# Splitting gate, cross and routing weights on GpSimd, with the up weights last

## The diff under test

GpSimd makes the high parts of the cross weights (in three pieces: keys, values, queries) and of the gate weights, each followed by its low part, and splits the routing weights. The splits of the up weights move behind these, and five of their six chunks behind the normalisation scale of lane 1. TensorE waits for the pieces of the cross weights where it first reads them. ScalarE and VectorE keep the order of the rest.

```diff
+        CROSS = [slice(STACK, 2 * STACK), slice(2 * STACK, 2 * STACK + D), slice(0, STACK)]
...
-            def cross_weights_lo():
-                pool.wait_ge(wx_hi, 1)
-                pool.tensor_tensor(WXL[:, :], xat[:, 0:2 * STACK + D], WXH[:, :].bitcast(F32),
-                                   ALU.subtract).then_inc(wx_lo, 1)
+            def cross_weights(i):
+                w = CROSS[i]
+                pool.wait_ge(ld_xat, 16)
+                pool.tensor_copy(WXH[:, w], xat[:, w]).then_inc(wx_hi, 1)
+                pool.wait_ge(wx_hi, i + 1)
+                pool.tensor_tensor(WXL[:, w], xat[:, w], WXH[:, w].bitcast(F32), ALU.subtract).then_inc(wx_lo, 1)
+            def gate_split_hi(c):
+                a, b = CHUNKS[c]
+                pool.wait_ge(ld_raw[0], 16)
+                pool.tensor_copy(GATE[0][:, a:b, :], raw_gate[:, a:b, :]).then_inc(gate_hi, 1)
+            def routing_weights():
...
             residual_bias(1, 0)
+            cross_weights(0)
             low_biases()
-            cross_weights_lo()
-            for c in range(0, 5):
+            cross_weights(1)
+            cross_weights(2)
+            for c in range(0, 4):
+                gate_split_hi(c)
                 gate_split_lo(c)
-            for c in range(0, 3):
-                up_split_hi(c)
+            gate_split_hi(4)
+            norm_scale(0, 1)
+            gate_split_lo(4)
+            residual_bias(0, 1)
+            gate_split_hi(5)
+            gate_split_lo(5)
+            routing_weights()
+            up_split_hi(0)
             up_split_lo(0)
-            up_split_lo(1)
-            for c in range(3, 6):
-                up_split_hi(c)
-            norm_scale(0, 1)
-            for c in range(2, 5):
-                up_split_lo(c)
-            residual_bias(0, 1)
-            up_split_lo(5)
-            gate_split_lo(5)
             residual_bias(1, 1)
             norm_scale(1, 1)
+            for c in range(1, 6):
+                up_split_hi(c)
+                up_split_lo(c)
...
-            cross_weights_hi()
             features(1)
...
             features(3)
-            for c in range(0, 4):
-                gate_split_hi(c)
             features(4)
...
             scores_out(0, 0)
-            gate_split_hi(4)
             keys_block(0, 0)
...
             scores_out(1, 1)
-            gate_split_hi(5)
             queries_hi(1)
...
             features(5)
-            routing_weights()
             features(6)
...
                 pe.wait_ge(bo_ok, 1)
+                pe.wait_ge(wx_lo, 2)
...
                     pe.wait_ge(v_ok, 2)
+                    pe.wait_ge(wx_lo, 3)
```

More of the change, by code:

```diff
@@ L395, in low_biases @@
                                    ALU.mult).then_inc(x_bias, 1)
-            def cross_weights_lo():
-                pool.wait_ge(wx_hi, 1)
-                pool.tensor_tensor(WXL[:, :], xat[:, 0:2 * STACK + D], WXH[:, :].bitcast(F32),
-                                   ALU.subtract).then_inc(wx_lo, 1)
+            def cross_weights(i):
[9 more added lines that the diff above has]
+            def routing_weights():
+                pool.wait_ge(ld_rt, 16)
+                pool.tensor_copy(WR[0][:, :], of(rt, RT, "wr")).then_inc(rt_hi, 1)
+                pool.tensor_copy(BD[:, :], of(rt, RT, "bd")).then_inc(rt_hi, 1)
+                pool.wait_ge(rt_hi, 2)
+                pool.tensor_tensor(WR[1][:, :], of(rt, RT, "wr"), WR[0][:, :].bitcast(F32),
+                                   ALU.subtract).then_inc(rt_lo, 1)
+                low = slice(2 * E, 4 * E)
+                pool.wait_ge(rt_lo, 1)
+                pool.tensor_tensor(BD[low, :], of(rt, RT, "bd")[low, :], BD[low, :].bitcast(F32),
+                                   ALU.subtract).then_inc(rt_lo, 1)
+                pool.wait_ge(rt_lo, 2)
             def gate_split_lo(c):
@@ L554, in sum_out @@
                                bias=of(rt, RT, "down_b")).then_inc(f_y[l], 1)
[L556 to L560, removed]
             def selector(half):
@@ L573, in value_weights_hi @@
                 act.activation(WVH[:, :], proj_bank[:, 0:D], ACT.Copy).then_inc(wv_hi, 1)
-            def cross_weights_hi():
-                act.wait_ge(ld_xat, 16)
-                act.activation(WXH[:, :], xat[:, 0:2 * STACK + D], ACT.Copy).then_inc(wx_hi, 1)
             def context_hi():
@@ L903, in output_bias @@
                 dve.tensor_tensor(bo_b[:, :], of(xat, XAT, "bo"), proj_bank[:, 0:D], ALU.add).then_inc(bo_ok, 1)
[L905 to L914, removed]
             def expert_step(n):
```

## What the kernel has to compute

```python
x = x + attn(layernorm(x))            # elu feature maps, 8 heads, blocks of 32
x = x + xattn(layernorm(x), ctx)      # softmax attention, 16 heads of 8
h = layernorm(x)
gate = silu(einsum('th,ehi->eti', h, Wg) + bg)
up = einsum('th,ehi->eti', h, Wu) + bu
down = einsum('eti,eih->eth', gate * up, Wd) + bd
routed = einsum('te,eth->th', top8_normalised(sigmoid(h @ Wr + br)), down)
x = x + shared_expert(h) + routed
```

## Where the time went without the edit

| what | us |
|---|---|
| median of 3 runs | 127.83 |
| profiled execution, time | 128.34 |
| profiled execution, span of the slowest core | 126.2 |
| busy: TensorE / VectorE / ScalarE / GpSimd | 114.0 / 89.7 / 72.4 / 28.4 |
| ScalarE waits for the gate weights, from | 17.28 |
| raw gate weights landed | 19.13 |
| first experts on TensorE, about | 72 |

### One profiled run, no edit

The page is one execution under the profiler, slowest core; times in us unless marked ns, Lnnn a source line. Parts: engine busy times, 40 slices in busy tenths (PEclk is TensorE's granted clock), DMA queues, the critical chain, the costliest instruction groups (busy, mean ns, idle before and its releaser), DMA issues.

```text
span 126.2 us, 3339 instructions; the slowest of 8 cores (123.0 to 126.2 us)
## 1 busy us (share of the span) xinstructions
PE 114.0 (90%) x1308; PEld 93.5 (74%) x1308; DVE 89.7 (71%) x244; ACT 72.4 (57%) x141; POOL 28.4 (22%) x50
## 2 busy tenths in 40 slices
PE   7997965899899997979998989999996999999991
PEld 2336854767775864869696878999976999999991
DVE  0576662894669579887989696788898767677751
ACT  4035949987998863456488586434592343434340
POOL 8351637993049221300002000002000000000000
PEclk9999999779999999999999999999999999999999
DMA  1929994000000008100000000000000000100001
GB/s 39 246 59 259 286 328 161 0 5 0 10 0 5 0 5 306 47 5 0 0 5 0 0 5 0 3 0 0 5 0 0 0 0 3 47 0 0 0 0 42
DMA packets 2558, 5.91 MB, mean 47 GB/s; under 512 B 240, under 2 KB 1776, under 8 KB 2160
## 3 DMA queue, kind: packets, MB, share of 16 engines
q1 hardware_dynamic: 2256, 5.25, 13.5%
q10 hardware_dynamic: 288, 0.46, 1.3%
HBM read 5.45 MB, written 0.26 MB: 45 GB/s over the span
## 4 chain that ended last, share of the span: by engine, by line
PE 57%; DVE 14%; DMA 14%; ACT 8%; issue 4%; SPq 1%; ACTq 0%; DVEq 0%
DMA raw_gate<-gate_in 9%; PE bank L1317 9%; PE bank L1036 8%; PE bank L1038 7%; PE bank L1037 7%; DMA proj<-proj_in 4%; PE bank L1042 3%; PE bank L1235 3%; PE bank L1300 3%; PE bank L1054 2%; PE bank L1253 2%; PE bank L1215 2%; DVE negm L799 2%; ACT HMK L498 2%; ACT KB L504 1%
## 5 line engine op out<-in xcount | busy, mean ns | idle before, releaser
L548 ACT ACTIVATE phi<-bank,rt 128x256 f32<-128x256 f32 x34 | 16.0, 474 | 22.6 <-PE bank L1038 22.6
L1317 PE MATMUL bank<-expf,raw_gate 128*128 128x256 f32 x60 | 17.8, 378 | 0.0
L1036 PE MATMUL bank<-XTH,GATE 128*128 128x256 f32 x34 | 14.6, 429 | 0.1
L867 DVE SCALAR_TENSOR_TENSOR upm<-bank,rt,phi 128x256 f32<-128x256 f32 x22 | 10.6, 483 | 5.4 <-ACT phi L548 5.2
L1036 PE MATMUL bank<-XTH,CH 128*128 128x256 f32 x32 | 10.4, 325 | 3.5 <-DVE CL L742 1.8
L1054 PE MATMUL bank<-zeros 128*128 128x512 bf16 x33 | 12.0, 502 | 0.9 <-POOL zeros L372 0.9
L751 DVE SCALAR_TENSOR_TENSOR phi<-expf,bank 128x512 f32<-128x512 f32 x11 | 7.4, 683 | 6.6 <-ACT expf L469 4.6
L799 DVE TENSOR_REDUCE negm<-bank 128x4 f32<-128x512 f32 x16 | 10.3, 683 | 1.0 <-PE bank L1215 0.9
L528 ACT ACTIVATE PT<-bank 128x512 f32<-128x512 f32 x16 | 8.7, 599 | 4.0 <-PE bank L1235 3.9
L879 DVE TENSOR_TENSOR expf<-upm,bank 128x256 f32<-128x256 f32 x22 | 9.3, 422 | 2.4 <-PE bank L1300 0.5
L504 ACT ACTIVATE KB<-KS,xat 128x512 fp32r<-128x512 f32 x16 | 10.8, 718 | 0.0
(11 more groups left out here) (162 smaller groups left out, 299.9 us busy)
## 6 DMA issues: line engine op xcount, KB each, us to landing
raw_gate<-gate_in SPq DMA_DIRECT2D x1, 1088.0 KB, 11.8
raw_up<-up_in SPq DMA_DIRECT2D x1, 1088.0 KB, 14.0
raw_gate<-down_in SPq DMA_DIRECT2D x1, 1088.0 KB, 4.8
xat<-xat_in SPq DMA_DIRECT2D x1, 775.5 KB, 6.6
X<-x_in SPq DMA_DIRECT2D x2, 128.0 KB, 4.5
proj<-proj_in ACTq DMA_DIRECT2D x1, 256.0 KB, 5.2
ctxT<-ctx_in SPq DMA_DIRECT2D x1, 256.0 KB, 7.5
wqkv<-wqkv_in ACTq DMA_DIRECT2D x1, 192.0 KB, 3.7
```

The lines of the kernel that those rows point to most:

```text
L548: act.activation(silu[n % 3], gu_bank[n % 2][:, 0:LW], ACT.Silu, bias=of(rt, RT, "gate_b")[:, u:u + 1]).then_inc(f_s, 1)
L867: dve.scalar_tensor_tensor(out=dst, in0=gu_bank[n % 2][:, LW:2 * LW], scalar=of(rt, RT, "up_b")[:, u:u + 1], in1=silu[n % 3], op0=ALU.add, ...
L1036: pe.matmul(dst, wh, mh, start=start, stop=False)
L1317: pe.matmul(dst, raw_down[:, u, :], hid[n % 4], start=first, stop=last).then_inc(f_d, 1)
```

## Expected

ScalarE's program order was taken to set the pace around the change. 127.8 - 2.9 (ScalarE) - 0.6 (VectorE) + 1.3 (burst) = 125.6 us; it said 125.5, range 123.7 to 127.3.

## On the chip

Run time went up by 2.4%.

| | before | changed |
|---|---|---|
| median of 8 runs, us | 127.75 | 132.82 |
| lowest and highest | 126.53 to 136.59 | 129.8 to 133.45 |
| profiled execution, time | 128.34 | 130.7 |
| its slowest span | 126.2 | 128.8 |

The changed kernel is slower: ratio 1.0237, 95% interval 1.0182 to 1.0292.

The account below looks back on a forecast made before the run.

Parts of the forecast that it names:

- the other side: Strongest counter-case: GpSimd and VectorE collide more, small VectorE operations of 50 to 60 us near 1 us; costs 5 us, near 129.
- ScalarE's wait for the gate weights: After the fourth head's exponential: 1.86 us wait plus 1.77 us copies leave ScalarE; 2.9 of 3.6 us counted as gained.
- burst of up splits: Chunks 1 to 5 behind lane 1's normalisation scale, some 7 us on GpSimd, slow VectorE's normalisation and maxima casts: 1.3 us lost.
- VectorE's routing split: VectorE loses this 2.5 us of work between 23.84 and 26.32 us; TensorE was slow there anyway, so 0.6 us gained.
- The earlier transfer of the down weights: Last gate chunk comes right behind the residual bias, so this transfer starts earlier; taken as room for GpSimd, no cost counted.

## Review

### Why the prediction was wrong

It said 125.5 us, with 129 us on the other side; the kernel took 132.82 us against 127.75 us before.

**The main cause was no term of it.** The step that failed is that the prediction put the change of TensorE's own program at nothing, without a reason. The change adds two waits there, one ahead of the cross attention's values and one ahead of its first queries, for semaphores that have long been reached. With only these two taken out (the keys wait for all pieces instead), the kernel took 127.07 us, level with the kernel before, and none of 104 cores was long (127.3 us or more) where 15 of 64 had been. So the waits make the whole loss: 5.7 us by the medians (132.82 and 127.07 us), or 5.0 us when each is taken against the kernel before of its own round. The one at the values is the likely one: a kernel with two waits at the values, the second on another semaphore for which TensorE really waited 1.10 us, and none for the weights at the queries, took 133.15 us. The wait at the queries alone was not tested.

What the waits do is seen in the packets that bring TensorE its instructions. The next block is fetched 1 us later against its use (2.70 us ahead of it where it was 3.66), where a block takes 2.2 to 2.7 us to come. That alone still did in six of the eight cores of the profiled run. In the other two the fetch came 3.3 and 4.5 us later than at that place of the program in the six, only after TensorE had run out of instructions. There TensorE stood still for 2.93 and 4.01 us in the middle of a loop, and its clock was at half from 44 to 48 us. The 15 long cores took 127.5 to 131.6 us, against 122.75 us (median) of those whose clock stayed at 0.99 or more, and each of the eight runs has at least one.

**The wait alone is not enough.** A second wait at the same place in the kernel before left it at 126.86 us, with no long core in 80. There the block is fetched 2.88 us ahead of its use. So it took the waits together with the new schedule; what of the schedule matters, the earlier attention or the earlier transfer of the down weights, was not separated. Why the fetch misses its place in some cores, and then in most of them starts only after TensorE has run out, is not settled. That the block has to be fetched some minimum ahead of its use fits the counts but was not tested by itself.

**ScalarE's wait for the gate weights, counted as 2.9 us.** The mechanism was right, the size was near that of the worst core. Before the change four of the eight cores waited for the weights (0.45 to 1.86 us) and four did not. On core 0, whose weights landed last, lane 0's first residual came 4.5 us earlier (35.06 to 30.59 us); on core 5, where ScalarE had not waited for the weights at all, 1.35 us (31.97 to 30.62 us); the median of the eight is 1.7 us. Part of core 0's 4.5 us is the clock: before the change its TensorE was starved from 20 to 24 us (2.22 of 4 us busy) and was granted 0.62 of the clock in the next 4 us, and after it 1.00. Core 0 in stretches, before (first fence) and changed (second, same columns):

```profile
core 0: us, PE busy (x) PEld busy (x) DVE busy (x) ACT busy (x) POOL busy (x), PEclk, DMA share, GB/s
20.00:24.00 4.00, 2.22 (x62) 1.74 (x64) 2.11 (x4) 4.00 (x10) 3.85 (x5) 0.95 0.10 35
24.00:28.00 4.00, 4.00 (x74) 2.80 (x67) 3.90 (x7) 3.41 (x7) 4.00 (x6) 0.62 0.01 4
```

```profile
24.00:28.00 4.00, 4.00 (x159) 3.26 (x158) 2.32 (x5) 3.54 (x8) 0.00 (x0) 1.00 0.02 4
```

On core 5 ScalarE now waits 1.31 us for TensorE where the copies stood. With the added waits and the burst of up splits both gone the kernel took 124.51 us against 127.05 us, 2.5 us of the 3.5 us counted for ScalarE and VectorE together. The 0.6 us for VectorE's routing split was not measured apart.

**The burst of up splits, counted as 1.3 us.** Right in place and kind, half of the size. The two normalisations took 1.59 us beside it and 0.60 us without, and one subtraction of 8 columns 0.97 us where it takes 0.17. From lane 1's residual to the logits of lane 0 an undisturbed core needed 23.96 us with the burst and 22.73 us without: that is the 1.3 us. But the time went from 127.07 to 124.51 us when the burst was broken up (both without the added waits), 2.6 us. The rest fits TensorE's clock: 30 of 104 cores had a mean clock below 0.99 with the burst, 1 of 32 without. The Trainium skill, page "SBUF — State Buffer", section "Who interferes with whom", says that a VectorE instruction with two inputs in SBUF contends with a GpSimd instruction that reads SBUF. The subtraction at 0.97 us agrees.

**The earlier transfer of the down weights, counted as harmless.** That held without the added waits: started early in the kernel before it left 127.59 us, ratio 0.9967, and the changed kernel without the waits had it early too, at 127.07 us. With the waits it did not hold: held back in the changed kernel it left 129.50 us, 3.3 us less, with 3 of 32 cores long against 15 of 64, and the one stand in its trace was shorter (2.35 us). With the burst broken up in both, holding it back took the kernel from 129.80 to 127.13 us. So with the waits in place the transfer makes the stands longer or more frequent; which of the two, the few runs don't tell.

**The way to the other side** named the collision of GpSimd and VectorE and priced it at 5 us. It is real and cost 2.6 us; the loss came from elsewhere, so the time lay on this side for another reason.

### What to carry to other kernels

A wait for something that has long been there can cost on an engine that runs a long unrolled program of small instructions: here two such waits put the fetch of the next block of instructions back by 1 us against its use and came with 15 long cores in 64, while one in the kernel before put it back by 0.5 us and cost nothing. Put such a guard on an earlier instruction that waits anyway, as the keys here (127.07 us). And where a stand is "issue", begins at the same instruction in each core and is there in some cores only, look at the packets of the instruction queues before anything else.

Read a wait for a transfer on several cores before pricing it: the slowest core had 1.9 us of it, four of the eight none. Filler work of GpSimd belongs in stretches where VectorE has slack, not directly behind a result that VectorE is waiting for; breaking the burst up was worth 2.6 us here.

### What the runs showed of the hardware that was not expected

- A block of 16 KB of TensorE's instructions took 2.2 to 2.7 us from the start of its packet to the first instruction that ran from it (nine stands of 0.99 to 5.19 us, in four kernels).
- In seven of these nine stands the packet itself started only 0.7 to 3.0 us after TensorE had stopped. In the 71 profiled cores without a stand it started about 220 to 270 matmuls and weight loads ahead of its use (at the 916th to 971st, for the 1190th), which is about one block.
- The loops of 16 and 64 small matmuls use up such a block quickly: on core 5 of the changed kernel the last 190 matmuls and weight loads ahead of the critical place took 1.04 us (38.01 to 39.05 us).
- With a large transfer in flight the fetch of the fifth block too comes at the end of the transfer, with no stand: in the six cores of the changed kernel that had none, within 0.4 us of the transfer's last packets (41.88 and 41.88 us on core 5) and at the 1380th to 1397th matmul or weight load; with the transfer held back at the 1241st to 1243rd in six cores of seven.
- Behind the stands of 2.93 and 4.01 us the clock was at 0.50 for a whole stretch of 4 us; behind the milder starving beside the burst it was at 0.57 to 0.65.
